# Shared blocks with rounding on ScalarE and split routing arithmetic, and routed rows weighed on ScalarE

### Which function is being tuned?

```python
logits = xf @ Wr
topk_p, topk_i = jax.lax.top_k(softmax(logits), 2)       # gates: normalized to sum 1
shared = new_gelu(xf @ Wfc_s + bfc_s) @ Wproj_s + bproj_s
for e in range(8):
    h = new_gelu(xf @ Wfc[e] + bfc[e]) @ Wproj[e] + bproj[e]
    routed = routed + h * gate[:, e:e + 1]
x = x + tanh(g_ffn) * (shared + routed)
```

### What was edited?

In shared blocks 1 to 3 (the second to the fourth) ScalarE makes `ht_hi`, and VectorE only `ht_lo`. `places` is cut into `expert_counts`, `places` and `experts_of_blocks`, with other work between them: the outputs of block 1 and the low parts of pairs 0 and 1 of block 2 come before the places themselves, and the experts of the blocks come after all four pairs. The row one-hot of the second choice is made by ScalarE as relu(1 - (iota - place)^2), in sixteen squares and one Relu. The gates are computed after the slots. At the end the routed rows are loaded in three pieces (5, 4 and 7 tiles) where there were five, and the output is stored in four. The first five tiles are weighed and added by VectorE as before; for the other eleven, ScalarE multiplies by the gates in place, and VectorE adds whole pieces of 4 and 7 tiles. The last block's second layer is done tile by tile.

```diff
@@ -77,7 +77,8 @@
 NBLOCKS = SHARED + BLOCKS
 LOADS = BLOCKS + 2
 ODD = FIRST % 2
-OUT_PARTS = [(0, 5), (5, 10), (10, 13), (13, 15), (15, 16)]
+Z_PARTS = [(0, 5), (5, 9), (9, 16)]
+OUT_PARTS = [(0, 5), (5, 9), (9, 14), (14, 16)]
 EPS = 1e-5
 SQ = -1.0 / 16.0
 ROW = 512
...
@@ -633,7 +641,7 @@
                 for par in range(2):
                     sp.wait_ge(z_out[par], 16 * tiles_stored(par, BLOCKS))
                 z_of = z_rows.rearrange("(k t p) d -> k p t d", k=TOPK, p=P)
-                for j, (t0, t1) in enumerate(OUT_PARTS):
+                for j, (t0, t1) in enumerate(Z_PARTS):
                     for k in range(TOPK):
                         sp.dma_start(zg[k][:, t0:t1, :], z_of[k, :, t0:t1]).then_inc(z_in[j], 16)
                 for q, (t0, t1) in enumerate(OUT_PARTS):
...
@@ -1039,6 +1047,7 @@
             def slot_table():
 
                 pe.wait_ge(table_in, 1)
+                pe.wait_ge(rows_set, 1)
                 for k in range(TOPK):
                     for t in range(TILES):
                         last = mm(misc[0][:, 0:QS], row_hot[:, k, t, :], col_hot[:, k, t, :],
...
@@ -1060,7 +1069,9 @@
             block_of(FIRST + BLOCKS - 1, BLOCKS, 1, "last")
             with pe.Fori(FIRST + BLOCKS, NBLOCKS - 1) as n:
                 block_of(n, LOADS - 1, 0, "last")
-            block_of(NBLOCKS - 1, LOADS - 1, 0, None)
+            first_layer(NBLOCKS - 1, LOADS - 1, range(PAIRS))
+            for i in range(BT):
+                second_layer(NBLOCKS - 1, LOADS - 1, 0, (i,))
 
         @block.scalar
         def _(act):
...
@@ -1180,7 +1191,24 @@
                              bias=b1_now[:, par, 2 * p + c:2 * p + c + 1])
                 last.then_inc(h_act, 1)
 
-            def block_of(n, par, biases, following=None, next_x=True, tiles=BT, next_tiles=BT):
+            def activations_high(n, p):
+
+                if p == 0:
+                    act.wait_ge(y_full, n * BT + 1)
+                act.wait_ge(h_act, n * PAIRS + p + 1 + H0)
+                A(ht_hi[:, 2 * p:2 * p + 2, :], h_f[:, p], ACT.Copy).then_inc(h_his, 1)
+
+            def last_rows_hot():
+
+                act.wait_ge(c_pool, 18)
+                act.wait_ge(pos_ready, 1)
+                for t in range(TILES):
+                    last = A(squares[:, t, :], iota_r[:, :], ACT.Square, bias=pos_rf[:, t:t + 1])
+                last.then_inc(squares_set, 1)
+                act.wait_ge(squares_set, 1)
+                A(row_hot[:, TOPK - 1], squares[:, :, :], ACT.Relu, bias=1.0, scale=-1.0).then_inc(rows_set, 1)
+
+            def block_of(n, par, biases, following=None, next_x=True, tiles=BT, next_tiles=BT, high=False):
 
                 if following:
 
...
@@ -1189,6 +1217,8 @@
                     pj_high(1, *following)
                 for p in range(PAIRS):
                     hidden(n, par, p, biases, tiles)
+                    if high:
+                        activations_high(n, p)
                     if following and p < 2:
                         pj_high(p + 2, *following)
                 if next_x:
...
@@ -1211,7 +1241,9 @@
             hi_of(y2t_hi[:, :, :], M_ALL - 2)
             split_x(1)
             for n in range(1, FIRST):
-                block_of(n, n % 2, None, (1, 1) if n == FIRST - 1 else None)
+                block_of(n, n % 2, None, (1, 1) if n == FIRST - 1 else None, high=n < FIRST - 1)
+                if n == 2:
+                    last_rows_hot()
             with act.Fori(0, HALF) as i:
                 block_of(i * 2 + FIRST, ODD, i * 2 + 3, (0, i + 2), True, BT, 1)
                 block_of(i * 2 + 1 + FIRST, 1 - ODD, i * 2 + 4, (1, i + 2), True, 1, BT)
...
@@ -1219,8 +1251,23 @@
                 block_of(i * 2 + FIRST, ODD, i * 2 + 3, (0, i + 2))
                 block_of(i * 2 + 1 + FIRST, 1 - ODD, i * 2 + 4, (1, i + 2))
             block_of(FIRST + BLOCKS - 1, ODD, BLOCKS + 2, (0, (LOADS + 1) // 2))
-            for n in range(FIRST + BLOCKS, NBLOCKS):
-                block_of(n, n % 2, biases_of(n), None, n < NBLOCKS - 1)
+            def weigh(k, tiles):
+
+                for t in tiles:
+                    last = A(zg[k][:, t, :], zg[k][:, t, :], ACT.Copy, scale=gates[:, k, t:t + 1])
+                last.then_inc(z_weighed, 1)
+
+            for n in range(FIRST + BLOCKS, NBLOCKS - 1):
+                block_of(n, n % 2, biases_of(n))
+            act.wait_ge(z_in[1], 16 * TOPK)
+            for k in range(TOPK):
+                weigh(k, range(*Z_PARTS[1]))
+            act.wait_ge(z_in[2], 16 * TOPK)
+            weigh(0, range(*Z_PARTS[2]))
+            t0, t1 = Z_PARTS[2]
+            for p in range(PAIRS):
+                hidden(NBLOCKS - 1, (NBLOCKS - 1) % 2, p, biases_of(NBLOCKS - 1))
+                weigh(1, range(t0 + p, t0 + p + 1 if p < PAIRS - 1 else t1))
 
 
         @block.vector
...
@@ -1467,6 +1514,12 @@
                 dve.wait_ge(dv, count[0] + count[1])
                 V.tensor_tensor(ht_lo[:, pair, rows], h_f[:, p, :, rows], ht_hi[:, pair, rows].bitcast(FP32), ALU.subtract).then_inc(h_ready, 1)
 
+            def activations_low(n, p):
+
+                pair = slice(2 * p, 2 * p + 2)
+                dve.wait_ge(h_his, (n - 1) * PAIRS + p + 1)
+                V.tensor_tensor(ht_lo[:, pair, :], h_f[:, p], ht_hi[:, pair, :].bitcast(FP32), ALU.subtract).then_inc(h_ready, 1)
+
             def outputs(n, par, i, done=1):
                 dve.wait_ge(y_full, n * BT + i + 2)
                 V.tensor_tensor(y_sb[:, par, i, :], y_bank[i][:, 0:D], b2_now[:, par, :], ALU.add).then_inc(y_evac, done)
...
@@ -1532,7 +1585,7 @@
                 link(last)
                 V.tensor_tensor(both[:, :, :], chosen[:, 0], chosen[:, 1], ALU.add).then_inc(counts_in, 1)
 
-            def places():
+            def expert_counts():
 
                 V.memset(cum[0][:, 0, :], 0.0)
                 V.memset(cum[1][:, 0, :], 0.0)
...
@@ -1572,6 +1625,9 @@
                 link(V.tensor_scalar(odd_min[:, :], odd_at[:, :], float(FULL), None, ALU.min))
                 link(V.tensor_scalar(odd_min[:, :], odd_min[:, :], end[:, NE - 1:NE], None, ALU.max))
                 link(V.tensor_tensor(odd_at[:, :], odd_at[:, :], odd_min[:, :], ALU.add))
+
+            def places():
+
                 V.tensor_tensor(far[:, :, :], slot[:, :, :], far_from[:, :].unsqueeze(1).to_broadcast([P, TILES, NE]), ALU.is_ge)
                 V.tensor_scalar(end[:, :], end[:, :], float(BT), None, ALU.mult)
                 link(V.tensor_scalar(far_by[:, :], odd_at[:, :], float(P), None, ALU.mult))
...
@@ -1586,7 +1642,10 @@
                 link(V.tensor_reduce(pos_f[:, :, :], work[:, :, :, :], axis=AX.X, op=ALU.add))
                 link(V.tensor_tensor(pos[:, :, :], pos_f[:, :, :], none_f[:, :, :], ALU.add))
                 V.tensor_scalar(pos_r[:, :, :], pos[:, :, :], P - 1, None, ALU.bitwise_and)
-                V.tensor_scalar(pos_q[:, :, :], pos[:, :, :], 7, None, ALU.logical_shift_right)
+                link(V.tensor_scalar(pos_q[:, :, :], pos[:, :, :], 7, None, ALU.logical_shift_right))
+                V.tensor_scalar(pos_rf[:, :], pos_r[:, TOPK - 1, :], -1.0, None, ALU.mult).then_inc(pos_ready, 1)
+
+            def experts_of_blocks():
 
                 link(V.tensor_tensor(passed[:, :, :], end[:, :].unsqueeze(1).to_broadcast([P, BLOCKS, NE]),
                                      iota_b[:, :].unsqueeze(2).to_broadcast([P, BLOCKS, NE]), ALU.is_le))
...
@@ -1599,11 +1658,7 @@
                 link(V.tensor_tensor(block_f[:, :], block_f[:, :], odd_f[:, :], ALU.subtract))
                 V.tensor_scalar(block_e[:, :], block_f[:, :], float(NE - 1), None, ALU.min).then_inc(blocks_ready, 1)
 
-            def rows_hot(k):
-                return V.tensor_tensor(row_hot[:, k], pos_r[:, k, :].unsqueeze(2).to_broadcast([P, TILES, P]),
-                                       iota_r[:, :].unsqueeze(1).to_broadcast([P, TILES, P]), ALU.is_equal)
-
-            def first_hot():
+            def columns_hot():
 
                 dve.wait_ge(c_pool, 18)
                 for k in range(TOPK):
...
@@ -1613,16 +1668,11 @@
                 for k in range(TOPK):
                     V.tensor_tensor(col_hot[:, k], col_hot[:, k].bitcast(FP32),
                                     from_end[:, k, :].unsqueeze(2).to_broadcast([P, TILES, QS]), ALU.mult)
-                rows_hot(0)
-
-            def second_hot():
-
-                gates_of()
-                rows_hot(1).then_inc(table_in, 1)
-
-            def both_hot():
-                first_hot()
-                second_hot()
+
+            def rows_hot():
+
+                V.tensor_tensor(row_hot[:, 0], pos_r[:, 0, :].unsqueeze(2).to_broadcast([P, TILES, P]),
+                                iota_r[:, :].unsqueeze(1).to_broadcast([P, TILES, P]), ALU.is_equal).then_inc(table_in, 1)
 
             def slots():
 
...
@@ -1670,10 +1720,34 @@
             choices()
             outputs(0, 0, 1)
             add_shared(0, 0)
```

(82 more changed lines are left out.)

### What did one profiled run look like?

How to read it: one execution, slowest core, us unless ns; L and a number is a source line. 1 busy time by engine, 2 the same in 40 slices (tenths; PEclk the granted TensorE clock), 3 DMA queues, 4 the chain that set the end, 5 groups by cost and what they waited for, 6 DMA issues and landing times.

```text
span 560.0 us, 13262 instructions
## 1 busy us (share of the span) xinstructions
PE 511.9 (91%) x4255; PEld 466.8 (83%) x4255; DVE 465.5 (83%) x1112; ACT 372.5 (67%) x1143; POOL 146.9 (26%) x181
## 2 busy tenths in 40 slices
PE   4779899899889899799999999999999999999993
PEld 3566566666666689799999999999999999999993
DVE  4665787787787799997898998998998999988588
ACT  2498898898898842225586787686785676756330
POOL 3200100000000012003255355354464454523100
PEclk9899999999999999799999999999999999999997
DMA  7855634336121110351586786876776767651653
GB/s 211 230 148 132 213 81 124 91 82 221 48 67 48 39 40 20 136 184 29 175 289 230 234 248 226 250 244 207 250 258 215 247 216 250 197 194 39 216 163 103
DMA packets 71246, 92.32 MB, mean 165 GB/s; under 512 B 11685, under 2 KB 58149, under 8 KB 71077
## 3 DMA queue, kind: packets, MB, share of 16 engines
q1 hardware_dynamic: 66405, 79.08, 44.6%
q0 software_dynamic: 4512, 12.33, 7.3%
q10 hardware_dynamic: 288, 0.39, 0.3%
HBM read 72.27 MB, written 12.24 MB: 151 GB/s over the span
## 4 chain that ended last, share of the span: by engine, by line
PE 58%; issue 25%; DVE 10%; ACT 2%; DMA 1%; SPq 1%; POOL 1%; DVEq 0%; POOLq 0%; ACTq 0%
PE scores L982 22%; PE products_pv L997 12%; PE turned L997 11%; PE misc L982 7%; DVE X L1704 2%; PE turned L968 1%; DVE pj_lo L1446 1%; PE turned L869 1%; DMA X<-in_x_dram 1%; SPq L408 1%; DVE fc_lo L1321 1%; PE misc L801 1%; PE products_pv L886 1%; ACT prob L1095 1%; ACT h_f L1179 1%
## 5 line engine op out<-in xcount | busy, mean ns | idle before, releaser
L1179 ACT ACTIVATE h_f<-scores,b_now 128x256 f32<-128x256 f32 (+1 forms) x186 | 73.6, 447 | 63.5 <-PE scores L982 44.2
L1095 ACT ACTIVATE prob<-scores,negmax 128x154 f32<-128x154 f32 x256 | 97.5, 400 | 24.2 <-DVE negmax L1273 24.2
L982 PE MATMUL scores<-rows_turned_hi,fc_hi 128*128 128x256 f32 (+1 forms) x372 | 104.3, 280 | 1.2 <-DVE fc_lo L1321 1.1
L982 PE MATMUL scores<-rows_turned_lo,fc_hi 128*128 128x256 f32 (+1 forms) x372 | 103.9, 279 | 0.0
L982 PE MATMUL scores<-rows_turned_hi,fc_lo 128*128 128x256 f32 (+1 forms) x372 | 103.9, 279 | 0.0
L1125 ACT ACTIVATE pj_hi<-raw_pj 128x512 fp32r<-128x512 f32 x100 | 60.3, 628 | 47.6 <-PE turned L997 46.8
L1273 DVE TENSOR_REDUCE negmax<-scores 128x2 f32<-128x308 f32 x128 | 59.3, 472 | 31.6 <-PE scores L855 30.3
L1468 DVE TENSOR_TENSOR ht_lo<-h_f,ht_hi 128x512 fp32r<-128x512 f32 (+1 forms) x124 | 78.0, 629 | 3.4
L997 PE MATMUL products_pv<-pj_hi,ht_hi 128*128 128x256 f32 x248 | 72.5, 292 | 4.2 <-DVE ht_lo L1468 4.0
L982 PEld LDWEIGHTS scores<-rows_turned_hi,fc_hi 128*128 128x128 f32 x372 | 70.6, 190 | 2.6 <-issue 2.6
L982 PEld LDWEIGHTS scores<-rows_turned_hi,fc_lo 128*128 128x128 f32 x372 | 70.6, 190 | 0.0
(11 more groups left out here) (214 smaller groups left out, 1379.9 us busy)
## 6 DMA issues: line engine op xcount, KB each, us to landing
raw_pj<-in_L_ffn_Wproj_dram SPq DMA_DIRECT2D x46, 512.0 KB, 5.1
raw_fc<-in_L_ffn_Wfc_dram SPq DMA_DIRECT2D x23, 1024.0 KB, 4.9
q_rows<-q_hi SPq DMA_DIRECT2D x56, 64.0 KB, 2.0
v_blocks<-fc_lo POOLq DMA_DIRECT2D x4, 640.0 KB, 6.1
vs<-v_blocks SPq DMA_DIRECT2D x4, 640.0 KB, 4.7
z_of_choice<-z_rows SPq DMA_DIRECT2D x4, 640.0 KB, 6.8
X<-in_x_dram SPq DMA_DIRECT2D x8, 256.0 KB, 5.2
x_rows<-y SPq DMA_DIRECT2D x8, 256.0 KB, 2.1
```

Of the source, the lines that this page charges most:

```text
L982: last = mm(h_bank[p][:, c * BN:c * BN + tiles * P], w[:, k, hid], xx[:, k, 0:tiles * P], start=k == 0 and i == 0, stop=k == KC - 1 and i ...
L1095: last = A(prob[:, n, h * KV:(h + 1) * KV], s_bank[(g * UNITS + u) % S_BANKS][:, (h - h0) * KV:(h - h0 + 1) * KV], ACT.Exp, bias=negmax[:, ...
L1179: last = A(h_f[:, p, c, 0:tiles * P], h_bank[p][:, c * BN:c * BN + tiles * P], ACT.Gelu_apprx_tanh, bias=b1_now[:, par, 2 * p + c:2 * p + ...
```

### How long did it take before?

| | before |
|---|---|
| median of 3 runs | 563.79 us (562.08 to 564.03) |
| profiled execution, its time | 561.78 us |
| its span, mean granted TensorE clock | 560.0 us, 0.981 |
| busy: TensorE matmul, VectorE, ScalarE, GpSimd | 511.9, 465.5, 372.5, 146.9 us |
| chain that ended last: TensorE, issue, VectorE, ScalarE, DMA | 58%, 25%, 10%, 2%, 1% |
| cast `ht_hi` by VectorE (L1462), mean of 124 | 419 ns |
| remainder `ht_lo` by VectorE (L1468), mean of 124 | 629 ns |
| GELU of 256 columns by ScalarE (L1179), mean of 186 | 447 ns |

### What was expected?

The prediction took VectorE's order to hold up TensorE in the shared blocks, with routed blocks following TensorE. Gains of 5.7 us there and 2.2 us at the end sum to 7.9 us: 563.8 to 556.0 us, range 553.0 to 560.0.

### Did it help?

Run time went down by 1.4%.

The kernel took 555.29 us (median of 4 runs, 554.88 to 555.9), where the kernel before took 563.62 us (562.08 to 564.03): a ratio of 0.9858, with a 95% interval of 0.9836 to 0.9879, or 8.3 us less by the medians (6.8 to 9.2 by the interval). The forecast was 556.0 us.

A forecast was written before the change was run, and what follows sets the result against it.

The forecast's parts named there:

- The wait: Shared blocks: with places cut in two, VectorE delivers pairs 2 and 3 at 233.1 and the table at 241.4.
- The size in the shared blocks: Shared blocks: nearly all of TensorE's 6.3 us beyond its needed work comes back, taken as 5.7 us.
- The end: Kernel's end: VectorE ends 4 us sooner, larger last stores give back 1.5 to 2 us; net gain 2.2 us.
- ScalarE's one-hot: Shared blocks: sixteen squares and one long Relu take 7 us, done by 239, with 2 us to spare.
- The other side: Routed blocks: if paced by weight loads, experts known 5 us later, ending at about 567 us; chance of slower 0.05.

### Why was the prediction right in sum, and where a step was not?

**The main cause.** The kernel gained 8.3 us (563.62 to 555.29) in two places, and the larger part comes from one wait of TensorE in the shared blocks. Before, it stood still for 4.0 us because VectorE worked through all of the places before it took block 1's outputs from PSUM and made block 2's activations; after, it waited 0.4 us. With the changes in the shared blocks alone the kernel took 557.17 us for 561.86 before on the same chip, 4.2 us less by the ratio of 0.9925. With those at the end alone it took 559.61 us, 2.5 us less by the ratio of 0.9956. The forecast was 7.9 us in all, 5.7 and 2.2.

**The wait: right.** The prediction said that with the places cut in two TensorE would find its inputs almost on time. It followed VectorE to the table's inputs at 241.4 and to the activations of block 2's pairs 2 and 3 at 233.1; they came at 242.7 and 234.6 in a run that had begun 1.1 us later. The new order and the work moved to ScalarE are worth this only together. The order alone, with all rounding and both one-hots on VectorE, took 564.98 us, 2.8 us more than before by the ratio: it moved the wait to the table, where TensorE stood for 2.5 us, and half clock followed for about 10 us. The move to ScalarE alone, in the old order, took 561.75 us, no change, with a wait of 3.7 us.

**The size in the shared blocks: the step that missed.** The prediction took TensorE's whole excess over its work, 6.3 us, wait and half clock together, and expected 5.7 of it back. From the end of block 1's first layer to the start of block 4's the profile shows 39.48 us before and 35.65 after: 3.8 us, two thirds of that. The wait gave 3.6 us. The half clock did not go away but moved. Before, the second layer of block 2 took 7.99 us (233.66 to 241.65) where full rate needs 5.6; after, that of block 3 took 7.06 us (247.00 to 254.06). So 2.4 us of clock loss became about 1.5. The wait and the clock together gave 3.6 + 0.9 = 4.5 us; 0.7 us of it was lost again in small differences of the matmuls' pace, 0.34 or 0.35 us for three at full clock. The 2.4 us are not fixed either: in another profile with the old shared blocks the clock fell 1.2 us after the wait and not 1.9 us before its end, and the stretch took 38.84 us.

**What moved the half clock: not the weight loads, and beyond that open.** In the changed kernel the loads of the experts' weights run under the table of slots, where they did not before. With these loads held back until the table was done, the clock still fell at the table, at a DMA share of 0.00. With the loads pushed under the table in the old kernel, it stayed at full rate there. So the load is not its cause. Before the fall in the changed kernel, at about 246.9, lie a wait of 0.4 us, 12.8 us earlier, and the table itself, 32 matmuls in 3.6 us, at whose end it falls (0.4 us behind it, and with the old end of the kernel 0.6 us ahead of it). The old kernel ran the same table at full clock and kept it. Which of the two matters, or both together, is open; a changed kernel without the 0.4 us wait, or without the table, was not tried. The Trainium skill, page "TensorE: Matmul & The Clock Gate", section "What's actually happening", says that the gate sets TensorE's rate by how busy it has been recently. The half clock in and behind the 4.0 us wait agrees. The fall at 246.9 came otherwise: between 234.17 and 246.90 TensorE's rows show it busy for 12.73 of 12.73 us at a granted clock of 1.00, and yet the clock fell behind them.

**The end: right.** The prediction had VectorE finish 4 us sooner and the larger last stores take back 1.5 to 2 us. Counted from the last block's first layer, VectorE ended after 14.99 us instead of 18.66, 3.7 us sooner. From its end to that of the span it took 3.6 us instead of 2.15, so 1.5 us came back, with a last store of 256 KB that landed after 3.2 us where one of 128 KB had taken 1.7. The net is 2.2 us in the profile and, with the end alone changed, 2.5 us in the time. ScalarE's fifteen weighings ahead of the last activations took 6.2 us (3.31 for eight and 2.91 for seven), nearly all in time in which it had nothing else to do.

**ScalarE's one-hot: right.** Sixteen squares took 4.80 us and the Relu 1.92 us, 6.7 us for an estimate of 7, and were done at 240.3, 2.4 us ahead of VectorE's own one-hot.

**The other side did not come.** The strongest way to a slower kernel was that the routed blocks hang on their weight loads, since the experts are known 6 us later. With these loads held back by another 8.5 us (first issue at 246.94 instead of 238.44) the changed kernel took 555.47 us: there is that much room.

**Why the sum fitted: in part by luck.** The shared blocks gave less than forecast (4.2 us by the ratio, 0.9925 with an interval of 0.9897 to 0.9954), the end slightly more; the product of the two ratios, 0.9881, would be 6.7 us, and the whole measured 8.3 us (6.8 to 9.2). The changed kernel with the weight loads held back, 555.47 us, also came to 0.9881 against the old kernel, which took 561.88 us there (13 runs) and 561.86 on another chip (13 runs), where the four runs of the comparison gave 563.62. So 6.7 us may well be nearer to what the change is worth than 8.3, and the hit within half a microsecond of 7.9 owes something to the scatter of the kernel before. The profiled pair differs by only 5.9 us, since it paired a run of before that was faster than its four timed ones with the slowest of after.

### What carries over to other kernels?

When serial arithmetic stands in an in-order engine ahead of the evacuation that another engine needs, cut it at the point where the other's inputs are due, and take work off the engine as well: here the work taken off alone gave nothing, the new order alone cost 2.8 us, and both gave 4.2. Count the wait itself as gained, and the half clock behind it only in part (here 0.9 of 2.4 us), because it can come back at another place. At the end of a kernel, weigh on the idle engine and sum long pieces on the busy one, but keep the last store small: its landing is paid in full.

### What did the runs show of the hardware?

- The granted clock fell to half in every kernel once in this region, whether TensorE waited 3.7 to 4.0 us (it fell 1.6 to 1.9 us before the wait's end and was low for the first 4.9 to 5.2 us of work in two profiles, and fell 1.1 to 1.2 us after it and was low for 3.4 us in two others) or 0.4 us (a fall 12 to 13 us after it, for 3.4 us). After waits of 1.2 and 2.5 us it was at half for about 10 us, all of it busy time.
- A DMA share of 1.12 at 382 GB/s under the table left the clock at 1.00, and at a share of 0.00 it fell.
- VectorE's addition of 128 x 1792 float32 took 2.02 us, where seven weigh-adds of 128 x 256 would take 7 x 0.43 = 3.0 us by the 5.21 us for twelve; ScalarE's Copy with a scale took 0.41 us for 128 x 256 (3.31 us for eight).
